# One attention visit a step, upper comparisons on ScalarE, and a value product in three rounded parts

### Which function is being tuned?

```python
q_c = h @ Wq_c.T + bq_c;  q = (q_c @ Wq_up.T + bq_up)      # 192 -> 32 heads x (128 + 64)
kv = h @ Wkv_c.T + bkv_c; kv_nope, kv_rope = kv[..., :64], kv[..., 64:]
k_nope, v = split(kv_nope @ Wkv_up.T + bkv_up)              # per head 128 and 128
attn = softmax(q @ concat(k_nope, k_rope).T / sqrt(192))
out = sum over heads of (attn @ v) @ Wo.T + bo
# x = x + layernorm(attention(layernorm(x)))

def nf4_quant_dequant(w):
    absmax = max |w| of each block of 64
    idx = searchsorted(bounds, w / absmax)                  # 15 bounds
    return NF4_CODE[idx] * absmax
h = silu(x @ dq1.T) * (x @ dq2.T);  y = h @ dq3.T           # dq of w1, w2, w3
# x = x + layernorm(ffn(layernorm(x)))
```

### What was edited?

Three things are done. The two `attend` visits of a step become one of four parts, in stage 6. Seven of the eight comparisons with upper bounds go to ScalarE as `Relu(2^60 * (w - bound))`, and VectorE clips each with a minimum and adds it in one instruction; what each engine does in which stage is laid out anew. The product with the value weights, before one fp32 product, becomes three fp32r products of high and low parts: ScalarE and GpSimd split the weights once in the prelude and the normalised context in every step. The normalisation moves from stage 1 to stage 0, the product from stage 3 to stage 4, the addition of its result from stage 4 to stage 5.

```diff
@@ TensorE
 def values(n, u, o):
-    pe.wait_ge(ctx_done, n + 1)
+    pe.wait_ge(ctx_split, n + 1)
     pe.wait_ge(wv_loaded[u], 8 * (n - u) + 16)
-    pe.matmul(o, m["wv_now"][:, u, :], m["ctx"][:, u, :], start=True, stop=True).then_inc(o_psum, 1)
+    three(o, (m["wv_now"][:, u, 0, :], m["wv_now"][:, u, 1, :]),
+          (m["ctx_hi"][:, :], m["ctx_lo"][:, :])).then_inc(o_psum, 1)
@@ TensorE, step
-    if tau == 1 and not (isinstance(n, int) and n < 2):
-        attend(n - 2, u, 2)
-        attend(n - 2, u, 3)
     if not (first and tau < 4):
         transposes(k - 4, (tau + 4) % 8)
     if tau == 6 and not first:
-        attend(n - 1, 1 - u, 0)
-        attend(n - 1, 1 - u, 1)
+        for j in range(TB):
+            attend(n - 1, 1 - u, j)
     if tau == 0:
         queries(n, 1, u)
-    if tau == 3 and not (isinstance(n, int) and n < 2):
+    if tau == 4 and not (isinstance(n, int) and n < 2):
         values(n - 2, u, bank(7))
@@ ScalarE
+def over(n, i):
+    act.wait_ge(scaled, 4 * n + 4)
+    if i > YS:
+        act.wait_ge(added, POS * n + i - YS + 1)
+    act.activation(m["over"][:, i % YS, :], m["w_n"][:, :], ACT.Relu, scale=FAR,
+                   bias=m["bounds"][:, i:i + 1]).then_inc(over_done, 1)
+def context_hi(n):
+    act.wait_ge(ctx_done, n + 1)
+    after(act, o_psum, n)
+    split_hi(m["ctx_hi"][:, :], m["ctx"][:, :]).then_inc(ctx_hi, 1)
+OVERS_AT = {2: (1,), 3: (2,), 5: (3, 4), 6: (5, 6), 7: (7,)}
@@ ScalarE, step, behind the exponential
     if tau == (0 if early else 1):
         queries_hi(2 * n + 1, 1, u)
+    if tau == 1 and not early:
+        context_hi(n - 2)
+    for i in OVERS_AT.get(tau, ()):
+        over(n + LEAD, i)
@@ GpSimd
+def context_lo(n):
+    pool.wait_ge(ctx_hi, n + 1)
+    pool.tensor_tensor(m["ctx_lo"][:, :], m["ctx"][:, :], m["ctx_hi"][:, :].bitcast(F32),
+                       ALU.subtract).then_inc(ctx_split, 1)
+with pool.Fori(1, NP // 2) as i:
+    for u in range(2):
+        context_lo(2 * i + u - 2)
+        chunk(2 * i + u + LEAD, u)
@@ VectorE, level
-    dve.tensor_scalar(to, m["w_n"][:, :], BOUNDS[NEG + i], STEPS[NEG + i],
-                      ALU.is_gt, ALU.mult).then_inc(above_done, 1)
+    if i == 0:
+        dve.tensor_scalar(m["w_pos"][:, u, :], m["w_n"][:, :], BOUNDS[NEG], STEPS[NEG],
+                          ALU.is_gt, ALU.mult).then_inc(added, 1)
     if i < NEG:
         ...
     if i >= 1:
-        dve.tensor_tensor(m["w_pos"][:, u, :], m["w_pos"][:, u, :], m["above"][:, i % 2, :], ALU.add)...
+        dve.wait_ge(over_done, (POS - 1) * n + i)
+        dve.wait_ge(added, POS * n + i)
+        dve.scalar_tensor_tensor(out=m["w_pos"][:, u, :], in0=m["over"][:, i % YS, :], scalar=STEPS[NEG + i],
+                                 in1=m["w_pos"][:, u, :], op0=ALU.min, op1=ALU.add).then_inc(added, 1)
@@ VectorE, step, behind the maximum
-LEVELS_AT = {1: (0,), 3: (1, 2), 4: (3,), 5: (4, 5), 6: (6,), 7: (7,)}
+LEVELS_AT = {3: (0, 1), 4: (2,), 6: (3, 4, 5, 6), 7: (7,)}
     if tau == 0:
+        if not (isinstance(n, int) and n < 2):
+            normalise(n - 2, u)
         chunk_max(c, u)
         chunk_guard(c, u)
         if not first:
             invert(n - 1, 1 - u)
     if tau == 1:
         chunk_scale(c, u)
-        if not (isinstance(n, int) and n < 2):
-            normalise(n - 2, u)
-    if tau == 4 and not (isinstance(n, int) and n < 2):
+    if tau == 5 and not (isinstance(n, int) and n < 2):
         add_output(n - 2, bank(7))
```

More of the change, by code:

```diff
@@ L73 @@
 KEPT_AT = 90784
+YS = 4
+FAR = 2.0 ** 60
 def after(engine, semaphore, value):
@@ L98, in layout @@
         ("m_st", [P, 2, 2, 2, 2, P], F32R),
+        ("wn_in", [P, HP, 2, 2 * P], F32), ("over", [P, YS, CH], F32), ("ctx_lo", [P, S], F32R),
         ("xt_hi", [P, 2, HT, S], F32R), ("xt_lo", [P, 2, HT, S], F32R),
-        ("wn_in", [P, HP, 2, 2 * P], F32), ("wk_in", [P, HP, 2, C], F32), ("wr_in", [P, HP, 2, 2, ROPE], F32),
-        ("wq_hi", [P, HT, 2 * P], F32R), ("wq_lo", [P, HT, 2 * P], F32R), ("wkv_lo", [P, HT, P], F32R),
+        ("wk_in", [P, HP, 2, C], F32), ("wr_in", [P, HP, 2, 2, ROPE], F32),
     ])
@@ L109, in layout @@
     quant = put(kept, [
-        ("w_in", [P, 2, CH], F32), ("w_n", [P, CH], F32), ("below", [P, NEG, CH], F32), ("above", [P, 2, CH], F32),
+        ("w_in", [P, 2, CH], F32), ("w_n", [P, CH], F32), ("below", [P, NEG, CH], F32), ("bounds", [P, POS], F32),
         ("w_neg", [P, CH], F32), ("w_pos", [P, 2, CH], F32), ("w_out", [P, 2, CH], F32), ("w_max", [P, 2, CH // BLK], F32),
@@ L116, in layout @@
         ("bias_now", [P, 2, 2], F32), ("qe_hi", [P, 2, S], F32R), ("qe_lo", [P, 2, S], F32R),
-        ("m_now", [P, 2, 2, 2, 2, P], F32R), ("wv_now", [P, 2, VD], F32), ("c_now", [P, 2, TB, C], F32),
+        ("m_now", [P, 2, 2, 2, 2, P], F32R), ("wv_now", [P, 2, 2, VD], F32R), ("c_now", [P, 2, TB, C], F32),
         ("inv_sum", [P, 2, S], F32),
         ("negmax", [P, 8], F32), ("rowsum", [P, 2, 8], F32), ("rinv", [P, 2, 8], F32),
-        ("ctx", [P, 2, S], F32),
+        ("ctx", [P, S], F32), ("ctx_hi", [P, S], F32R),
     ])
@@ L125, in layout @@
         ("kv_f", [P, S], F32), ("wkv_hi", [P, HT, P], F32R), ("bqc", [P, 2], F32), ("bkvc", [P, 1], F32),
+        ("wq_hi", [P, HT, 2 * P], F32R), ("wq_lo", [P, HT, 2 * P], F32R), ("wkv_lo", [P, HT, P], F32R),
+        ("wv_in", [P, 4, VD], F32), ("wv_st", [P, 4, 2, VD], F32R),
         ("bqn", [P, NH], F32), ("bqr", [P, NH], F32),
@@ L157, in block_kernel @@
         c_rows = nc.dram_tensor("c_rows", (P, B, TB, C), F32, kind="Internal").ap()
+        wv_rows = nc.dram_tensor("wv_rows", (P, PAIRS, 2, VD), F32, kind="Internal").ap()
         m_rows = nc.dram_tensor("m_rows", (P, NH, 2, 2, P), F32, kind="Internal").ap()
@@ L194, in block_kernel @@
         m_stored = [sem(f"m_stored{u}") for u in range(2)]
+        wv_in, wv_hi, wv_split, wv_stored = (sem(n) for n in ("wv_in", "wv_hi", "wv_split", "wv_stored"))
+        ctx_hi, ctx_split = sem("ctx_hi"), sem("ctx_split")
         bvs_done, dve_consts, rope_bias = sem("bvs_done"), sem("dve_consts"), sem("rope_bias")
         chunk_in, chunk_out = ([sem(f"{n}{u}") for u in range(2)] for n in ("chunk_in", "chunk_out"))
-        scaled, below_done, above_done, pos_done, pool_step, chunk_done = (
-            sem(n) for n in ("scaled", "below_done", "above_done", "pos_done", "pool_step", "chunk_done"))
+        scaled, below_done, over_done, added, pool_step, chunk_done = (
+            sem(n) for n in ("scaled", "below_done", "over_done", "added", "pool_step", "chunk_done"))
         m_loaded, c_loaded, wv_loaded = (
@@ L271, in store_chunk, with load_wv_in, store_wv @@
                 sp.dma_start(dq[:, bass.ds(n * CH, CH)], m["w_out"][:, u, :]).then_inc(chunk_out[u], 16)
+            def load_wv_in(g):
+                if g > 0:
+                    sp.wait_ge(wv_split, g)
+                sp.dma_start(m["wv_in"][:, :, :], wv_upT[:, 4 * g * VD:4 * (g + 1) * VD].rearrange("p (g c) -> p g c", g=4)
+                             ).then_inc(wv_in, 16)
+            def store_wv(g):
+                sp.wait_ge(wv_split, g + 1)
+                sp.dma_start(wv_rows[:, 4 * g:4 * (g + 1), :, :], m["wv_st"][:, :, :, :].bitcast(F32)).then_inc(wv_stored, 16)
             def load_m(n, u, first=False):
@@ L289, in load_wv @@
                     sp.wait_ge(o_psum, n - 1)
-                sp.dma_start(m["wv_now"][:, u, :], wv_upT[:, bass.ds((n % PAIRS) * VD, VD)]).then_inc(wv_loaded[u], 16)
+                sp.dma_start(m["wv_now"][:, u, :, :].bitcast(F32),
+                             wv_rows[:, bass.ds(n % PAIRS, 1), :, :].rearrange("p a h c -> p (a h) c")).then_inc(wv_loaded[u], 16)
             reload_heads(1, range(0, 2))
@@ L294, in _ @@
             load_chunk(0, 0)
+            load_wv_in(0)
             reload_heads(1, range(2, HP))
@@ L299, in _ @@
             load_m(0, 0, True)
-            reload_heads(2, range(2, HP))
-            reload_heads(3)
-            reload_heads(B)
+            for g in range(PAIRS // 4):
+                store_wv(g)
+                if g < PAIRS // 4 - 1:
+                    load_wv_in(g + 1)
+                reload_heads(2 + (g + 1) // 2, range(2 * ((g + 1) % 2), 2 * ((g + 1) % 2) + 2))
+            reload_heads(B, range(2, HP))
+            sp.wait_ge(wv_stored, 16 * PAIRS // 4)
             for u in range(2):
@@ L370, in _ @@
             store_chunk(NCH - 1, 1)
+            sp.wait_ge(chunk_out[1], 8 * NCH)
+            load_dq(1)
             sp.wait_ge(x1_in, 16)
+            sp.wait_ge(o_psum, NP)
             load_x1(1)
-            sp.wait_ge(chunk_out[1], 8 * NCH)
-            with sp.Fori(1, FT) as i:
+            with sp.Fori(2, FT) as i:
                 load_dq(i)
@@ L580, in _ @@
                 transposes(8 * (NP - 1) + tau, tau)
-            attend(NP - 2, 0, 2)
-            attend(NP - 2, 0, 3)
             turn_weights(0, 0)
@@ L708, in projection_hi, with values_weights @@
```

(84 more changed lines are left out.)

### What did one profiled run look like?

The page is one execution under the profiler, slowest core; times in us unless marked ns, Lnnn a source line. Parts: engine busy times, 40 slices in busy tenths (PEclk is TensorE's granted clock), DMA queues, the critical chain, the costliest instruction groups (busy, mean ns, idle before and its releaser), DMA issues.

```text
span 1568.6 us, 29882 instructions
## 1 busy us (share of the span) xinstructions
PE 1527.9 (97%) x7572; PEld 1080.9 (69%) x7572; DVE 1230.7 (78%) x3031; ACT 876.1 (56%) x1950; POOL 489.9 (31%) x598
## 2 busy tenths in 40 slices
PE   6989999999999999999999999999979999999997
PEld 5866666666666666666666666666648888888886
DVE  6989999999999999999999999999974552444413
ACT  4556676666666766666667666666633432222211
POOL 0244444444444444444444444444410000000000
PEclk9989999999999999999999999999989999999998
DMA  8732322223223223232232222322423301010000
GB/s 283 244 118 67 93 64 78 82 64 84 75 67 92 64 73 87 64 84 75 67 93 64 79 81 64 87 73 68 116 77 82 81 21 41 0 53 0 27 1 27
DMA packets 110226, 119.91 MB, mean 76 GB/s; under 512 B 36977, under 2 KB 80113, under 8 KB 110193
## 3 DMA queue, kind: packets, MB, share of 16 engines
q1 hardware_dynamic: 109904, 118.71, 26.5%
q10 hardware_dynamic: 288, 0.79, 0.1%
HBM read 97.36 MB, written 22.02 MB: 76 GB/s over the span
## 4 chain that ended last, share of the span: by engine, by line
PE 92%; DVE 5%; DMA 1%; ACT 1%; SPq 1%; issue 1%; DVEq 0%; ACTq 0%
PE banks L392 17%; PE banks L495 15%; PE banks L394 15%; PE banks L393 15%; PE banks L481 15%; PE banks L504 3%; PE banks L470 2%; PE banks L474 2%; PE banks L473 2%; PE banks L472 2%; PE banks L471 2%; PE banks L526 1%; PE banks L516 1%; DMA x_all<-x_dram 1%; DMA m_rows<-m_st 1%
## 5 line engine op out<-in xcount | busy, mean ns | idle before, releaser
L893 POOL TENSOR_TENSOR w_neg<-below,w_neg 128x256 f32<-128x256 f32 x396 | 351.2, 887 | 327.0 <-DVE below L968 321.7
L797 ACT ACTIVATE prob<-banks,negmax 128x512 f32<-128x512 f32 x512 | 355.6, 694 | 172.9 <-DVE negmax L1208 169.5
L778 ACT ACTIVATE prob_t<-banks 128x512 f32<-128x512 f32 x512 | 307.3, 601 | 165.0 <-PE banks L481 150.7
L1208 DVE TENSOR_REDUCE negmax<-banks 128x1 f32<-128x512 f32 x512 | 348.2, 680 | 8.5 <-PE banks L394 3.3
L481 PEld LDWEIGHTS banks<-ident,prob 128*128 128x128 f32 x2048 | 249.7, 140 | 112.5 <-issue 52.9
L481 PE MATMUL banks<-ident,prob 128*128 128x128 f32 x2048 | 310.4, 274 | 1.4 <-ACT prob_t L778 1.4
L495 PE MATMUL banks<-prob_t,c_now 128*64 128x512 f32 x1024 | 247.7, 605 | 0.0
L392 PE MATMUL banks<-kv_lo,qe_hi 128*128 (+1 forms) x512 | 243.5, 476 | 4.0 <-DVE qe_lo L926 4.0
L394 PE MATMUL banks<-kv_hi,qe_hi 128*128 (+1 forms) x512 | 202.3, 395 | 0.0
L393 PE MATMUL banks<-kv_hi,qe_lo 128*128 (+1 forms) x512 | 201.3, 393 | 0.0
L972 DVE TENSOR_TENSOR w_pos<-w_pos,above 128x256 f32<-128x256 f32 x462 | 191.2, 414 | 2.3
(11 more groups left out here) (123 smaller groups left out, 2204.1 us busy)
## 6 DMA issues: line engine op xcount, KB each, us to landing
m_now<-m_rows SPq DMA_DIRECT2D x64, 512.0 KB, 3.3
inv_sum<-inv_row SPq DMA_DIRECT2D x128, 128.0 KB, 3.0
w_in<-w_ffn_dram SPq DMA_DIRECT2D x66, 128.0 KB, 2.7
dq<-w_out SPq DMA_DIRECT2D x66, 128.0 KB, 2.6
m_rows<-m_st SPq DMA_DIRECT2D x16, 512.0 KB, 3.9
c_now<-c_rows SPq DMA_DIRECT2D x64, 128.0 KB, 2.5
dq_in<-dq SPq DMA_DIRECT2D x22, 256.0 KB, 2.8
wn_in<-wq_nope_dram SPq DMA_DIRECT2D x16, 256.0 KB, 3.8
```

Source lines behind the costliest of these rows:

```text
L778: act.activation(m["prob_t"][:, u, s, :, t * P:(t + 1) * P], bank(4 + tau % 2).rearrange("p (j q) -> p j q", j=TB), ACT.Copy).then_inc(pro ...
L797: act.activation(m["prob"][:, tau, :], bank(tau % 4), ACT.Exp, bias=m["negmax"][:, tau:tau + 1], accum_out=m["rowsum"][:, u, tau:tau + 1]) ...
L893: pool.tensor_tensor(m["w_neg"][:, :], m["below"][:, i, :], m["minus1"][:, :] if i == 0 else m["w_neg"][:, :], ALU.add).then_inc(pool_step, 1)
L1208: dve.tensor_reduce(m["negmax"][:, tau:tau + 1], bank(tau % 4), AX_X, ALU.max, negate=True).then_inc(max_done, 1)
```

### How long did it take before?

| what | before |
|---|---|
| median of three runs | 1572.94 us |
| the profiled execution's own time | 1571.51 us |
| its span | 1568.6 us |
| TensorE busy in the stretch from 400 to 600 us | 200.00 us of 200 |
| VectorE busy there | 184.62 us |
| ScalarE busy there | 136.25 us |
| GpSimd busy there | 89.79 us |
| granted clock of TensorE there | 1.00 |
| value products: first and last start | 124.4 and 1157.6 us |
| mean of one maximum (VectorE, 128x512) | 680 ns |
| mean of one copy of turned exponentials (ScalarE) | 601 ns |
| mean of one sum of two 128x256 tiles on VectorE | 414 ns |

### What was predicted before the run?

TensorE, busy without a gap, was taken as the bound: 0.3 us a step saved against waits of 1.6 and 0.1 gave net +1.4 us, +87 us over 62 steps, less a few at the ends: 1650 us, range 1575 to 1695.

### What happened to the run time?

Run time went up by 19.1%.

The changed kernel takes 1873.4 us (median of four runs, 1869.73 to 1873.92) against 1571.45 us for the kernel before beside it: ratio 1.191, interval 1.1876 to 1.1944. That is 302 us more, or 4.87 us a step if all of it is put on the 62 steps that hold the whole change. The sums for the context run from 113.6 to 1155.7 us in the kernel before and from 124.7 to 1455.9 us in the changed one, so 289 of the 302 us lie between the first and the last of them, 4.6 us a step. The forecast was 1650 us, 1575 to 1695: right in its direction, and far too small.

A forecast was written before the change was run, and what follows sets the result against it.

The forecast's parts named there:

- TensorE is full, so only its own work and its new waits count: In the 64 steps TensorE is busy without a gap, about 16.3 us a step; freed VectorE time is off that path.
- TensorE's own work shrinks by 0.3 us a step: Fewer type changes around the rounded value products and one context visit save 0.3 us a step, 18 us over the steps.
- The queries' remainder becomes what TensorE waits for: Stage 0 queries must be split before the stage 4 scores; TensorE newly waits there, about 1.6 us a step.
- almost no slack before and 2.6 us of TensorE's work leaving the stretch ahead: Before stage 4, remainder done 603.76, product began 603.89; 1.94 us visit and value product leave, so TensorE arrives 2.6 us earlier.
- It is ready 8.0 us after the stage 7 scores, TensorE is there after 6.4, so the wait is 1.6 us: Before the stage 4 scores, counted from the end of stage 7 scores: remainder about 8.0 us, TensorE about 6.4, wait 1.6.
- The chain that the prediction names: Stage 7 addition after ScalarE's last comparison, stage 0 maximum and normalisation, maximum 1, exponential 1, rounding, remainder: about 8.0 us.
- The split context adds 0.1 us: The split context, behind the same rounding as the queries' remainder, adds about 0.1 us to TensorE's wait.
- The other side: VectorE and ScalarE, relieved in stages 3 to 6, run ahead; only the saving remains, about 1555 us; faster by over 0.5%: 0.17.

### Why was the prediction right in direction and wrong in size?

**The main cause.** In each step TensorE waits about 3.0 us more than before, 2.5 us of it for the remainder of the queries (143.7 us over 57 steps), and behind that wait its clock stands at 1.2 GHz for a while, which costs about 2 us more. The remainder is what ScalarE's rounding leaves of the queries; VectorE makes it, and the scores of stage 4 need it. It is late because VectorE is: four levels of weight rounding packed into stage 6, and a fifth in stage 7 that waits 1.33 us for ScalarE, hold back the maxima on which the chain to it hangs. (A level is a comparison with a lower bound, which GpSimd then adds, and the addition of an upper one.) Packed levels alone do not do it: put into the kernel before they cost 61 us (1631.9 us). It takes with them the moved normalisation and, above all, the value product's new place and form, as the sum further down shows. With the levels, and ScalarE's comparisons ahead of them, spread over stages 3 to 6 and every other part of the change kept, the kernel took 1598.9 us against 1873.4.

**TensorE is full, so only its own work and its new waits count.** Right. The relief that the change meant for VectorE bought nothing in this layout. With the comparisons put back on VectorE, in the changed kernel's stages, the kernel took 1868.0 us.

**TensorE's own work shrinks by 0.3 us a step.** About right. With the levels spread, TensorE waited 0.7 us a step (18.7 + 6.9 = 25.6 us over 36 steps) while the step grew by only 0.45 us (1598.9 - 1571.2 = 27.7 us over 62), so the work shrank by about 0.26 us. The one visit alone, in the kernel before, saved about 0.2 us and lost it to a new wait: 1577.0 us against 1571.2.

**The queries' remainder becomes what TensorE waits for.** Right in place. With the rounding of these queries one stage earlier, and the same work, the kernel took 1728.0 us. The reason it gave, almost no slack before and 2.6 us of TensorE's work leaving the stretch ahead, holds only in part: with the visit alone moved, in the kernel before, the wait was 0.28 us a step, and with the visit and the normalisation moved beside packed levels it was 1.7 us.

**It is ready 8.0 us after the stage 7 scores, TensorE is there after 6.4, so the wait is 1.6 us.** This is the step that failed: the term was mis-sized. In one step of the changed kernel, 738 to 751 us, the remainder was ready after 9.3 us, and TensorE lost 2.55 us there and 0.37 us just before. TensorE's side was right: without that 0.37 us it was there after 6.5. The chain that the prediction names has nothing for the levels of stage 6, which stand ahead of the stage 7 maximum; that maximum started 1.7 us behind its scores, and from there the chain took 7.6 us. An estimate from the same rows: had each of the four levels taken the 0.53 us of the first, they would have ended at about 741.0 us, just as the scores did. But the comparison of each of the other three lasted 0.82 us and not 0.28: each comparison frees GpSimd to add, and the next one then stands behind that addition. The kernel before had this too, in a single comparison:

```profile
604.92 0.77 POOL L893 TENSOR_TENSOR w_neg<-below,w_neg 128x256 f32<-128x256 f32 x1 [1.92 <-DVE below L968]
605.01 0.83 DVE L964 TENSOR_SCALAR above<-w_n 128x256 f32<-128x256 f32 x1
```

No run took GpSimd's additions away, so this part is read from the rows and not shown by an experiment. The Trainium skill, "SBUF — State Buffer", section "Who interferes with whom", says that a `tensor_scalar` of VectorE can enter a mode that takes the pair of ports it shares with GpSimd, and that whichever of the two issues first then has the pair for its whole instruction while the other stands still. The 0.28 and 0.82 us, with additions of 0.77 us, agree.

**The split context adds 0.1 us.** No wait for it shows in the changed kernel's rows. It stays hidden behind the remainder.

**What the prediction left out altogether: the clock.** It put the cost of a lower clock at nothing: it priced the wait as time lost and took the work behind it at full speed. In the kernel after, the clock was 0.50 from 707 to 713 us, right behind a wait, and products then started 0.43 us apart in place of 0.23. Over the steps it was 0.90, before 1.00. With 11 unread products put into the wait, 2.77 us of added work a step, the clock over the whole kernel went from 0.923 to 0.990 and the time from 1873.4 to 1762.6 us. That is 1.8 us a step, of the same size as what is left when the waits are taken from the loss: 4.87 - 3.0 + 0.26 = 2.1 us, or 1.9 with the 4.6 us a step that lie between the first and the last sum for the context. The Trainium skill, "TensorE: Matmul & The Clock Gate", section "HAM oscillation — how this bites in real kernels", describes a kernel in which a repeated wait ahead of each burst of products throttles the clock every time anew; the trace here agrees, with a clock of 0.50 behind one such wait and 0.90 over the steps.

**How the parts add up.** Built up from the kernel before, the packed levels cost 61 us (1631.9), the one visit beside them nothing more (1621.1, 11 us less), the normalisation in stage 0 another 60 us (1681.5). The kernel that differs from the changed one only in having the comparisons on VectorE took 1868.0 us, so 187 us, most of the loss, come with the rest: the value product moved behind the scores of stage 4 and made in three parts, with the splitting that it needs, the later addition, and another order inside a level (1.38 us a level and not 1.28). The prelude and the end have little part in it: 180 of the 187 us lie between the first and the last sum for the context. Without this last step the wait was 1.7 us a step at a clock of 1.00; with it, it was 2.6 us (76.0 us over 29 steps) at 0.90. So of its 3.0 us a step 0.9 are wait, and the rest has the size of what the low clock costs. A product of 0.7 us that had stood ahead of the waiting scores went behind them, and the clock fell. This last step was not divided further: how much of it is the move and how much the splitting stays open. Putting the visit back into two parts in the changed kernel, which had been expected to cure it, brought only 50 us (1822.8): TensorE then reaches stage 7 earlier and VectorE's levels are in its way all the same.

**The other side**, that VectorE and ScalarE would run far enough ahead for the remainder to come in time (about 1555 us), did not come true. With the levels spread it came near: 1598.9 us, with a wait of 0.5 us a step left for the remainder.

### What carries over to other kernels?

When work of the bounding engine is moved, look at what its old place was covering: here 1.9 us of visit and 0.7 us of product stood between queries and the scores that need them, with 0.1 us to spare. Side work on an engine of the chain belongs where nobody waits for that engine, in small pieces; with the same eight levels and the rest of the change in place, the kernel was 28 us over the kernel before when they were spread and 302 us over it when they were packed. A wait of TensorE that comes back every step may have to be priced twice, once as time and once as the clock behind it: here it had the second price in the kernels that waited 2.0, 2.5 and 2.6 us a step at one place, and not in the one that waited 1.7. Unread products put into the wait show the second part nearly by itself.

### What did the runs show of the hardware that was not expected?

- The clock did not follow the wait smoothly. With one wait of 1.7 us a step it was 1.00 over the steps; with 2.0 us (58.6 over 29 steps) 0.92, with 2.6 us 0.90. With 0.7, 1.0 and 0.2 us at three places of a step (23.3, 32.4 and 5.3 us over 32 steps) it was 0.99.
- A comparison of 128x256 on VectorE takes 0.28 us alone and 0.82 us when GpSimd's addition of 0.77 us has begun just before. When each comparison releases the addition that delays the next, the pair falls into step: comparisons started at 739.40, 740.48 and 741.56 us.
- ScalarE's comparison of the same tile took 514 ns on average, more than half of its 696 ns for an exponential twice as wide: moving seven of them costs ScalarE 3.6 us a step.
